# Moving the second affine and the sum into X from GpSimd to VectorE, and keeping the shared expert's output on chip

## The chip, the cores and the metric

One core of one Trainium2 chip runs the whole program in one launch. The metric is the device time of that launch in microseconds (us), lower is better. The engines are TensorE (PE in the rows, its weight loads PEld), VectorE (DVE), ScalarE (ACT), GpSimd (POOL) and the sync engine (SP), which here only issues DMA transfers. SBUF is the on-chip memory that all engines read, PSUM the one that TensorE writes.

## The reference

Two layers, each in the form x = x + LN(layer(LN(x))), on x of 2 x 2048 rows of 128.

```python
# attention layer
h   = performer_attn(x)                  # 16 heads of 8, features of 32, then @ wo
x   = layernorm(x + h, ln1_g, ln1_b)
h2  = gelu(x @ w1 + b1) @ w2 + b2
x   = layernorm(x + h2, ln2_g, ln2_b)
# expert layer
shared      = silu(x @ shared_w1.T) @ shared_w2.T
gate_logits = x @ gate_w.T               # 8 experts
top_k_gates, top_k_idx = top_k(gate_logits, 2); gates = softmax(top_k_gates)
expert_out  = silu(x @ experts_w1[e]) @ experts_w2[e]
out         = shared + sum over the two experts of gate * expert_out
```

The second affine of the title is the gain ln2_g and the bias ln2_b of the last layernorm of the attention layer. What follows it is one more layernorm without gain, whose result is added into x: this is the sum into X.

## The kernel before, in words

The 4096 rows are 8 groups (n = 0 to 7) of 512, and a group is 4 tiles of 128 rows, one row to a partition; so a tile of a group has 128 partitions and 512 columns. Each engine has a program of its own, written out in order, and they wait for each other by semaphores.

- Up to about 172 us: queries, keys, features and the sums over a sequence.
- 172 to about 412 us: `pipeline(stage)`. Every engine calls its own `stage(n, g, k)` for the items k of a group. A step takes all groups in flight, and group n is two items behind group n - 1, so VectorE and GpSimd do odd items of several groups in one step and even ones in the next; two steps make a round, in which every group in flight moves on two items. What an engine does in a round stands in the order of n, the oldest group first.
- 412 to 560 us: 39 blocks of 256 rows, each of one expert. SP loads a block's rows, TensorE multiplies, and GpSimd scatters the results.
- To the end: SP loads the results back, VectorE adds the two experts' rows and the shared output, and takes the last layernorm.

The items that the change touches, in order for a group: VectorE adds the residual and takes statistics (`stats(2)`, item 9), GpSimd makes the root from them (`rstd`, L445 and L449, and `neg_mean`, L519 and L522); ScalarE normalises (L992, item 10); GpSimd applies the affine (L499 times the gain, L501 plus the bias); VectorE takes statistics of that (item 11: L1109 and L1113), GpSimd the root; ScalarE normalises (item 12); GpSimd adds into X (L538); VectorE takes statistics of X (item 13), GpSimd the root (L445 and L449); VectorE normalises X into the packed row PL (L1120, item 14). Then TensorE multiplies with the gate (L819), VectorE picks the two best experts (L1322 to L1342, item 17, with the casts L1333 and L1340), TensorE counts ranks (L828 to L835, item 18), and VectorE makes the slot of each row (L1350 to L1361, item 19; L1350 waits for the count of TensorE's rank products, `s_rt`). GpSimd then scatters the 512 rows, each for two experts, to the DRAM tensor xs at these slots: eight indirect transfers L505 of 128 rows, four in item 20 and four in item 21. VectorE's first affine, for the first layernorm with gain, is the pair L1287 and L1289 on tiles of the same size.

The shared expert: items 23 to 26 are TensorE's L607 to L609 (up), ScalarE's silu (L1037) and TensorE's L853 (down). In item 27 ScalarE waits for L853's count (`s_sd`) and, from the third group on, for the store of two groups before, and copies the product from PSUM to one of two tiles in PK (L1043); in item 28 it issues the store of that tile to the DRAM tensor sh (L1047).

In GpSimd's stage the items of several groups meet: in a round with scatters it does item 20 of the oldest group, then X's sum (item 12) and the affine (item 10) of later ones, then item 21 of the oldest, and after it the root steps of items 13, 11, 9 and 4. After the pipeline SP issues eight stores of filler rows to xs (L381), once VectorE has the counts, then, when all scatters and fillers have landed, the blocks' loads (L393), and behind the eighth of these the eight loads of sh (L398). The block loop begins on TensorE with L873, which waits for ScalarE's last L1043, and on ScalarE with L1059.

The three places in GpSimd's `stage` that the change takes out read:

```python
if k == 10:
    affine(n, s_no[2], NY[n % 2], NY[n % 2], rows_s[:, 3, :], rows_s[:, 4, :], s_n2g, s_y2)
...
if k == 12:
    pool.wait_ge(s_no[3], n + 1)
    eng.tensor_tensor(row(X, n), row(X, n), NY[n % 2], ALU.add).then_inc(s_x1, 1)
```

Of the kernel before, what the change touches and what calls it, by code (L numbers as in the profile page):

```python
# [42 lines left out]
P = 128  # L43
D = 128
B, S = 2, 2048
T = 4
# [32 lines left out]

def build(nc, xs, ys, sh, x, wqkv, wqkT, omT, wo, cols, rows, w1, w2, ew1T, ew2T, gwT, out):  # L80
    x_v = x.rearrange("b (g p t) d -> (b g) p (t d)", p=P, t=T)
# [3 lines left out]
    with ExitStack() as ctx:  # L85
# [138 lines left out]
        SPR = mid[:, 0:SPARE // P * RW].rearrange("p (c w) -> p c w", w=RW)  # L224
        FIL = pq[:, GB * CH * GW - E * 2 * RW:].rearrange("p (e a w) -> p e a w", e=E, a=2)
        half = pq[:, 4 * 2 * GW:]
# [3 lines left out]
        W1S = HT  # L230
        SH = [PK[:, q, :, 0:P] for q in range(2)]
        HS = [[HT[:, c, :] for c in range(EC)], [MID[:, 0, :]] + list(parts(pq, *[GW] * (EC - 1)))]
# [18 lines left out]
        s_ve = sem("var_eps")  # L251
        s_shst = [sem(f"shared_stored{q}") for q in range(2)]
        s_xT, s_xh, s_xl = sem("xn_turned"), sem("xn_hi"), sem("xn_lo")
# [31 lines left out]
        s_ysc = [sem(f"result_scattered{q}") for q in range(UNROLL)]  # L285
        s_shl = sem("shared_loaded")
        s_ya, s_acc, s_bn5, s_mv5, s_ve5, s_nm5, s_no5, s_out = (sem(n) for n in (
# [53 lines left out]
        def _(sp):  # L341
# [46 lines left out]
            for k in range(NBLK):  # L388
                q = k % UNROLL
                row = sp.value_load(ROW[0:1, k:k + 1], min_val=0, max_val=XROWS - BW)  # L390

                wait(sp, s_ysc[q], k // UNROLL * 32)
                sp.dma_start(XS[q], xs[bass.ds(row, BW)].rearrange("(p a) w -> p a w", a=2)).then_inc(s_bx[q], 16)  # L393
                if k == UNROLL - 1:
                    for h in range(2):
                        sp.wait_ge(s_shst[h], 16 * (NG // 2))
                    for n in range(NG):
                        sp.dma_start(SUM[n], sh[n]).then_inc(s_shl, 16)  # L398

# [8 lines left out]
        def _(pool):  # L408
# [85 lines left out]

            def affine(n, s_in, src, dst, gain, bias, s_mid, s_end):

                pool.wait_ge(s_in, n + 1)
                d, u = (v.rearrange("p (t d) -> p t d", t=T) for v in (dst, src))
                eng.tensor_tensor(d, u, gain.unsqueeze(1).to_broadcast([P, T, D]), ALU.mult).then_inc(s_mid, 1)  # L499
                pool.wait_ge(s_mid, n + 1)  # L500
                eng.tensor_tensor(d, d, bias.unsqueeze(1).to_broadcast([P, T, D]), ALU.add).then_inc(s_end, 1)  # L501

            def scatter_rows(g, t):
# [20 lines left out]
            def stage(n, g, k):  # L524
                if k == 4 and n >= GB:
                    rstd(1, n)
                if k == 9:
                    rstd(2, n)
                    neg_mean(2, n)
                if k == 10:  # L530
                    affine(n, s_no[2], NY[n % 2], NY[n % 2], rows_s[:, 3, :], rows_s[:, 4, :], s_n2g, s_y2)
                if k == 11:
                    rstd(3, n)
                    neg_mean(3, n)
                if k == 12:

                    pool.wait_ge(s_no[3], n + 1)
                    eng.tensor_tensor(row(X, n), row(X, n), NY[n % 2], ALU.add).then_inc(s_x1, 1)  # L538
                if k == 7 and n == NG - 1:

                    pool.wait_ge(s_num, 2 * NG)
                    zero_rows(FIL, 3, [[BW, E], [1, 2]], RESULTS, 2)
                if k == 13:
                    rstd(4, n)
                if k == 20:

                    pool.wait_ge(s_cpy, n + 1)
                    hold(s_slot, n + 1, at=5 + g)
                    scatter_rows(g, 0)
                    scatter_rows(g, 1)  # L550
                if k == 21:
                    scatter_rows(g, 2)
                    scatter_rows(g, 3)
# [358 lines left out]
        def _(act):  # L912
# [83 lines left out]
            def stage(n, g, k):  # L996
# [41 lines left out]
                if k == SHARED + 4:  # L1038
                    act.wait_ge(s_sd, n + 1)
                    if n >= 2:  # L1040

                        act.wait_ge(s_shst[n % 2], 16 * (n // 2))
                    A(SH[n % 2], pQKV[:].rearrange("p (c f) -> p c f", c=CH), ACT.Copy).then_inc(s_sh, 1)  # L1043
                if k == SHARED + 5:

                    act.wait_ge(s_sh, n + 1)
                    act.dma_start(sh[n].rearrange("p (c f) -> p c f", c=CH), SH[n % 2]).then_inc(s_shst[n % 2], 16)  # L1047

            pipeline(stage)

            for q in range(2):
                act.wait_ge(s_shst[q], 16 * (NG // 2))

# [38 lines left out]
        def _(dve):  # L1092
# [183 lines left out]
            def stage(n, g, k):  # L1276
# [26 lines left out]
                if k == 9:  # L1303
# [5 lines left out]
                    stats(2, n, R2)  # L1309
                if k == 11:  # L1310
                    hold(s_y2, n + 1, at=3)
                    stats(3, n, NY[n % 2])
                if k == 13:
                    hold(s_x1, n + 1, at=4)
                    stats(4, n, row(X, n))
# [137 lines left out]

            dve.wait_ge(s_shl, 16 * NG)
            for n in range(NG + 2):
# [48 lines left out]
```

## Time and profile before

| | |
|---|---|
| median of 3 runs | 604.86 us (602.97 to 605.91) |
| the profiled execution, its own time | 606.93 us |
| its span | 605.0 us |
| TensorE's granted clock over the span | 0.899 of full speed |
| busy TensorE | 462.4 us, 76% |
| busy VectorE | 299.8 us, 50% |
| busy ScalarE | 260.6 us, 43% |
| busy GpSimd | 270.1 us, 45% |

The span is the time between the first and the last instruction of the profiled execution, and its own time is 1.9 us longer. Busy shares are means over the whole span; no engine is busy all of the time, and which of them holds up the others differs from stretch to stretch. An instruction's line in the rows is the line of the kernel before, even where it is in a helper. In views by engine, an idle time before an instruction stands in brackets, with what ended it; "issue" there means nothing that the profile shows, and "remote" a release that the profile puts down to none of this core's engines and queues.

### The profile page before, as it was taken

What the parts mean: (1) busy time and instruction counts of PE and PEld (TensorE: products, weight loads), DVE (VectorE), ACT (ScalarE), POOL (GpSimd) and SP (SyncE); (2) the same over time, 40 slices, a digit from 0 to 9 for tenths busy, and PEclk for the clock granted to TensorE, in tenths of its full rate; (3) what the DMA queues carried; (4) which work ended last, traced back from release to release, by engine and by line L of the source; (5) the groups of instructions that cost most, each with busy time, mean ns of one, the idle gap of its engine ahead of it and who ended that gap; (6) DMA issues with size and microseconds to landing.
All of it is one profiled execution on the core that took longest, in us unless ns stands there. A gap on an engine that the chain in (4) does not pass through costs nothing.

```text
span 605.0 us, 10616 instructions
## 1 busy us (share of the span) xinstructions
PE 462.4 (76%) x3392; PEld 356.5 (59%) x3392; DVE 299.8 (50%) x1274; ACT 260.6 (43%) x540; POOL 270.1 (45%) x392
## 2 busy tenths in 40 slices
PE   4799999999979998689424765597999999997000
PEld 2577766676654666467214543366998888887000
DVE  5887885786572477995444302300322222231394
ACT  2545444444444556554543312242444444443053
POOL 7200000110001366678878875500566565556492
PEclk9899999999999999999768877787999999999555
DMA  8910010000000000001010221345122222221532
GB/s 274 354 58 18 2 36 1 2 2 1 2 1 0 1 2 0 2 2 36 18 33 27 64 71 57 108 126 173 59 75 74 76 73 85 72 63 42 209 134 87
DMA packets 23221, 38.10 MB, mean 63 GB/s; under 512 B 4384, under 2 KB 14880, under 8 KB 22912
## 3 DMA queue, kind: packets, MB, share of 16 engines
q1 hardware_dynamic: 13248, 23.78, 12.0%
q0 software_dynamic: 4544, 9.45, 4.8%
q10 hardware_dynamic: 5376, 4.20, 2.1%
q8 instruction: 30, 0.49, 0.4%
q14 instruction: 23, 0.19, 0.1%
HBM read 21.74 MB, written 15.66 MB: 62 GB/s over the span
## 4 chain that ended last, share of the span: by engine, by line
PE 57%; DVE 12%; POOL 11%; another core or an unknown queue 6%; issue 5%; ACT 5%; DMA 2%; SPq 0%; POOLq 0%; DVEq 0%; ACTq 0%
PE pPK L609 6%; PE pPQ L891 6%; POOL xs L505 5%; PE pPK L607 3%; PE pPK L608 3%; PE pF L607 3%; PE pKV L684 3%; PE pF L609 3%; PE pF L608 3%; PE pQKV L807 2%; PE pPK L800 2%; PE pQKV L853 2%; PE pF L713 2%; POOL rs L449 2%
## 5 line engine op out<-in xcount | busy, mean ns | idle before, releaser
L578 POOL DMA_INDIRECT ys<-MID,PQT x78 | 75.7, 971 | 24.3 <-issue 24.3
L445 POOL TENSOR_TENSOR ve<-mv,eps 128x4 f32<-128x4 f32 x40 | 8.1, 202 | 166.4 <-DVE mv L1113 166.2
L505 POOL DMA_INDIRECT xs<-PL,SLOT x64 | 62.8, 981 | 19.8 <-issue 19.8
L607 PE MATMUL pPK<-XFH,E1H 128*128 128x512 f16 x32 | 15.5, 486 | 49.5 <-ACT HT L1037 27.0
L1420 DVE TENSOR_SCALAR MID<-pPQ,PQT 128x128 f32<-128x128 f32 x38 | 11.6, 346 | 84.0 <-remote 75.7
L449 POOL TENSOR_TENSOR rs<-ve,halves 128x4 f32<-128x4 f32 x40 | 40.7, 1018 | 3.1
L438 POOL TENSOR_TENSOR held<-halves 128x1 f32<-128x1 f32 x47 | 9.1, 194 | 72.0 <-DVE MID L1420 63.9
L891 PE MATMUL pQKV<-E,HT 128*128 x320 | 39.0, 275 | 0.0
L607 PEld LDWEIGHTS pPK<-XFH,E1H 128*128 128x128 f16 x32 | 3.8, 120 | 58.1 <-ACT HT L1037 30.5
L891 PEld LDWEIGHTS pQKV<-E,HT 128*128 128x128 f32 x320 | 37.3, 192 | 0.2
L891 PE MATMUL pPQ<-E,HT 128*128 x304 | 37.0, 275 | 0.0
L891 PEld LDWEIGHTS pPQ<-E,HT 128*128 128x128 f32 x304 | 35.4, 192 | 0.2
L800 PE MATMUL pPK<-ATX,w_s 128*128 128x512 f32 x64 | 32.8, 638 | 3.2 <-ACT ATX L1012 1.7
L1059 ACT ACTIVATE PK<-pT 128x256 f16<-128x256 f32 x20 | 7.7, 383 | 63.3 <-PE pPK L609 59.3
L1185 DVE TENSOR_REDUCE MX<-pPK 128x16 f32<-128x512 f32 x32 | 21.8, 681 | 25.1 <-PE pPK L609 25.0
L807 PE MATMUL pQKV<-w_s,HT 128*128 128x128 f32 x256 | 32.2, 287 | 0.5 <-ACT HT L1017 0.3
L807 PEld LDWEIGHTS pQKV<-w_s,HT 128*128 128x128 f32 x256 | 30.8, 201 | 0.9 <-ACT HT L1017 0.6
L1017 ACT ACTIVATE HT<-pPK,cols_s 128x512 f32<-128x512 f32 x32 | 21.7, 689 | 21.9 <-PE pPK L800 21.5
L1069 ACT ACTIVATE HT<-pF,wunscale 128x512 f32<-128x512 f32 x40 | 25.9, 687 | 7.9 <-PE pF L609 7.7
L931 ACT ACTIVATE PK<-pPK 128x512 f32<-128x512 f32 x32 | 19.2, 598 | 21.3 <-PE pPK L667 21.3
L938 ACT ACTIVATE PQT<-pF 128x512 f32<-128x512 f32 x32 | 19.2, 599 | 19.1 <-PE pF L707 19.1
L992 ACT ACTIVATE MID<-MID,nm,rs 128x128 f32<-128x128 f32 x64 | 25.7, 480 | 0.5 <-POOL nm L522 0.4
(258 smaller groups left out, 1311.1 us busy)
## 6 DMA issues: line engine op xcount, KB each, us to landing
PQT<-xs SPq DMA_DIRECT2D x39, 132.0 KB
PQT<-in_ew1T SPq DMA_DIRECT2D x1, 2304.0 KB, 9.8
E<-in_ew2T SPq DMA_DIRECT2D x1, 2304.0 KB, 11.6
X<-in_x SPq DMA_DIRECT2D x8, 256.0 KB, 6.4
HT<-in_ew1T SPq DMA_DIRECT2D x8, 256.0 KB, 4.7
sh<-PK ACTq DMA_DIRECT2D x8, 256.0 KB
PQT<-sh SPq DMA_DIRECT2D x8, 256.0 KB, 4.2
PQT<-ys SPq DMA_DIRECT2D x4, 512.0 KB
```

Source lines behind the costliest of these rows:

```text
L449: eng.tensor_tensor(rs[:, j, g, :], ve[:, j, g, :], halves[:], ALU.pow).then_inc(s_rs[j], 1)
L505: eng.indirect_dma_start(xs, bass.IndirectOffsetOnAxis(SLOT[:, g, t, a:a + 1], 0), PL[:, g, t, a, :], None).then_inc(s_scat[g], 16)
L578: eng.indirect_dma_start(ys, bass.IndirectOffsetOnAxis(XS[q][:, t, ID_AT:ID_AT + 1].bitcast(U32), 0), Y[q][:, t, :], None).then_inc(s_ysc[ ...
L607: nc.tensor.matmul(o, a[0], b_[0], start=True, stop=False)
L608: nc.tensor.matmul(o, a[0], b_[1], start=False, stop=False)
L609: return nc.tensor.matmul(o, a[1], b_[0], start=False, stop=stop)
L800: nc.tensor.matmul(pPK[c % 2][:], w1_s[:, c * P:(c + 1) * P], X1T, start=True, stop=True).then_inc(s_up, 1)
L807: m = nc.tensor.matmul(pQKV[:, t * P:(t + 1) * P], HT[:, c, t * P:(t + 1) * P], w2_s[:, c, :], start=(c == 0), stop=(c == FC - 1))
L891: m = nc.tensor.matmul(outs[k % 2][:, t * P:(t + 1) * P], h[:, c, t * P:(t + 1) * P], w[c], start=(c == 0), stop=(c == EC - 1))
L992: s = A(NY[n % 2][:, t * D:(t + 1) * D], src[:, t * D:(t + 1) * D], ACT.Identity, scale=rs[:, j, g, t:t + 1], bias=nm[:, j - 2, g, t:t + 1])
L1069: A(HT[:, k % 2 * 2 + h, :], banks[k % 2 * 2 + h][:], ACT.Silu, scale=wunscale[:]).then_inc(s_si, 1)
L1185: v.tensor_reduce(MX[:, i % 2, 1, :], pPK[i % 2][:].rearrange("p (h m) -> p h m", m=M), AX_X, ALU.max).then_inc(s_mxk, 1)
```

## The change

VectorE gets the affine's two halves ahead of the statistics of item 11, and the sum into X ahead of those of item 13; GpSimd's items 10 and 12 and its helper `affine` go. ScalarE's L1043 writes to SUM[n], the place in the upper half of the tile PQT from which VectorE reads the shared output at the end; the tensor sh, its stores, its loads and the waits for them go, and VectorE's end waits for the copies instead of for the loads. The tile FIL of the filler rows moves to columns 1984 to 4096 of PQT.

```diff
-        FIL = pq[:, GB * CH * GW - E * 2 * RW:].rearrange("p (e a w) -> p e a w", e=E, a=2)
+        FIL = pq[:, 4 * 2 * GW - E * 2 * RW:4 * 2 * GW].rearrange("p (e a w) -> p e a w", e=E, a=2)
-        SH = [PK[:, q, :, 0:P] for q in range(2)]
...
-                if k == UNROLL - 1:
-                    for h in range(2):
-                        sp.wait_ge(s_shst[h], 16 * (NG // 2))
-                    for n in range(NG):
-                        sp.dma_start(SUM[n], sh[n]).then_inc(s_shl, 16)
...
-                if k == 10:
-                    affine(n, s_no[2], NY[n % 2], NY[n % 2], rows_s[:, 3, :], rows_s[:, 4, :], s_n2g, s_y2)
-                if k == 12:
-
-                    pool.wait_ge(s_no[3], n + 1)
-                    eng.tensor_tensor(row(X, n), row(X, n), NY[n % 2], ALU.add).then_inc(s_x1, 1)
...
                 if k == SHARED + 4:
                     act.wait_ge(s_sd, n + 1)
-                    if n >= 2:
-
-                        act.wait_ge(s_shst[n % 2], 16 * (n // 2))
-                    A(SH[n % 2], pQKV[:].rearrange("p (c f) -> p c f", c=CH), ACT.Copy).then_inc(s_sh, 1)
-                if k == SHARED + 5:
-
-                    act.wait_ge(s_sh, n + 1)
-                    act.dma_start(sh[n].rearrange("p (c f) -> p c f", c=CH), SH[n % 2]).then_inc(s_shst[n % 2], 16)
+                    A(SUM[n], pQKV[:], ACT.Copy).then_inc(s_sh, 1)
...
                 if k == 11:
+                    dve.wait_ge(s_no[2], n + 1)
+                    y = NY[n % 2].rearrange("p (t d) -> p t d", t=T)
+                    v.tensor_tensor(y, y, rows_s[:, 3, :].unsqueeze(1).to_broadcast([P, T, D]), ALU.mult).then_inc(s_n2g, 1)
+                    dve.wait_ge(s_n2g, n + 1)
+                    v.tensor_tensor(y, y, rows_s[:, 4, :].unsqueeze(1).to_broadcast([P, T, D]), ALU.add).then_inc(s_y2, 1)
                     hold(s_y2, n + 1, at=3)
                     stats(3, n, NY[n % 2])
                 if k == 13:
+                    dve.wait_ge(s_no[3], n + 1)
+                    v.tensor_tensor(row(X, n), row(X, n), NY[n % 2], ALU.add).then_inc(s_x1, 1)
                     hold(s_x1, n + 1, at=4)
                     stats(4, n, row(X, n))
...
-            dve.wait_ge(s_shl, 16 * NG)
+            dve.wait_ge(s_sh, NG)
```

The lines of the changed kernel are numbered anew. GpSimd before, in the round of the first scatters (held is a scratch column, ve and rs the root, nm the negated mean, MID holds the tile NY):

```order
L519 TENSOR_TENSOR nm<-mv,rs 128x4
L522 TENSOR_TENSOR nm<-zeros,nm 128x4
L438 TENSOR_TENSOR held<-halves 128x1
L505 DMA xs<-PL,SLOT 36608x132 x4
L538 TENSOR_TENSOR X<-X,MID 128x512
L499 TENSOR_TENSOR MID<-MID,rows_s 128x512
L501 TENSOR_TENSOR MID<-MID,rows_s 128x512
L505 DMA xs<-PL,SLOT 36608x132 x4
L445 TENSOR_TENSOR ve<-mv,eps 128x4
L449 TENSOR_TENSOR rs<-ve,halves 128x4
```

GpSimd in the changed kernel, at the same place:

```order
L503 TENSOR_TENSOR nm<-mv,rs 128x4
L506 TENSOR_TENSOR nm<-zeros,nm 128x4
L430 TENSOR_TENSOR held<-halves 128x1
L489 DMA xs<-PL,SLOT 36608x132 x8
L437 TENSOR_TENSOR ve<-mv,eps 128x4
L441 TENSOR_TENSOR rs<-ve,halves 128x4
```

The sum and the affine between the two halves of the scatters are gone, and the eight transfers follow each other; the root steps stand right behind them.

VectorE before, behind the picking of the experts of a group, with the statistics of X (item 13) and of the affine's output (item 11) of later groups:

```order
L1342 TENSOR_SCALAR IDS<-IDS 128x8
L1104 MEMSET held 128x1
L1109 BN_STATS st<-X 128x6 x4
L1104 MEMSET held 128x1
L1113 BN_AGGR mv<-st 128x2 x4
L1104 MEMSET held 128x1
L1109 BN_STATS st<-MID 128x6 x4
```

VectorE in the changed kernel, at the same place:

```order
L1317 TENSOR_SCALAR IDS<-IDS 128x8
L1288 TENSOR_TENSOR X<-X,MID 128x512
L1072 MEMSET held 128x1
L1077 BN_STATS st<-X 128x6 x4
L1072 MEMSET held 128x1
L1081 BN_AGGR mv<-st 128x2 x4
L1281 TENSOR_TENSOR MID<-MID,rows_s 128x512
L1283 TENSOR_TENSOR MID<-MID,rows_s 128x512
L1072 MEMSET held 128x1
L1077 BN_STATS st<-MID 128x6 x4
```

The sum stands in front of the first statistics and the two halves of the affine in front of the second, all on 128x512.

ScalarE before, with the second group's copy of the shared output (L1043, behind the store of the first group; PL is the packed row, TH the gates):

```order
L1047 DMA sh<-PK 512x1x128
L1008 ACTIVATE PL<-PL 128x4x128
L1043 ACTIVATE PK<-pQKV 128x4x128
L1037 ACTIVATE MID<-pPK,wunscale 128x512
L1037 ACTIVATE PQT<-pPK,wunscale 128x512 x3
L1029 ACTIVATE TH<-GA 128x4
```

ScalarE in the changed kernel, at the same place:

```order
L986 ACTIVATE PL<-PL 128x4x128
L1018 ACTIVATE PQT<-pQKV 128x512
L1015 ACTIVATE MID<-pPK,wunscale 128x512
L1015 ACTIVATE PQT<-pPK,wunscale 128x512 x3
L1007 ACTIVATE TH<-GA 128x4
```

The store is gone, and the copy writes to PQT.

## Rows read from the trace of the kernel before

**Rows 1.** Stretches: busy us of PE, PEld, DVE, ACT, POOL, clock, DMA.

```profile
...
215.00:260.00 45.00, 37.23 (x241) 25.84 (x240) 35.91 (x193) 27.36 (x55) 28.63 (x46) 0.96 0.00 1
260.00:341.00 81.00, 49.08 (x310) 36.20 (x309) 43.55 (x297) 36.14 (x73) 67.15 (x89) 0.81 0.09 30
...
```

**Rows 2.** Chain of waits, 200 to 345 us: start, us, piece.

```profile
...
247.61 1.21 DVE I8f L1333
...
260.81 1.17 DVE SLOT L1361
265.93 1.01 POOL rs L449
...
```

**Rows 3.** Order of time on GpSimd, 264 to 342 us: start, length, instruction.

```profile
...
271.32 1.83 POOL L505 DMA_INDIRECT xs<-PL,SLOT  x1 [0.44 <-issue]
...
276.98 1.28 POOL L538 TENSOR_TENSOR X<-X,MID 128x512 f32<-128x512 f32 x1
...
280.98 1.00 POOL L505 DMA_INDIRECT xs<-PL,SLOT  x1 [0.15 <-issue]
...
335.26 1.28 POOL L538 TENSOR_TENSOR X<-X,MID 128x512 f32<-128x512 f32 x1
336.71 0.98 POOL L505 DMA_INDIRECT xs<-PL,SLOT  x1 [0.17 <-issue]
...
```

**Rows 4.** Waits of VectorE, 215 to 266 us: total, times, longest.

```profile
...
DVE st L1109 <- issue: 2.1, 2, 1.5
...
```

**Rows 5.** Groups of VectorE's instructions, 172 to 341 us: busy us, mean ns.

```profile
...
L1289 DVE TENSOR_TENSOR XN<-XN,b 128x512 f32<-128x512 f32 x8 | 5.5, 692 | 0.3
L1287 DVE TENSOR_TENSOR XN<-MID,rows_s 128x512 f32<-128x512 f32 x8 | 5.4, 670 | 0.1
...
```

**Rows 6.** Line L1333: count, ns least/median/most.

```profile
...
L1333 DVE CAST I8f<-I x8: 156/172/1226, 247.6 to 368.0; 128x8 f32<-128x8 uint32 x8
...
```

**Rows 7.** All waits, 340 to 425 us.

```profile
...
ACT PK L1043 <- remote: 32.2, 3, 14.8
...
ACT PK L1059 <- DMA sh<-PK: 2.7, 1, 2.7
...
```

**Rows 8.** Order of time on ScalarE, 330 to 416 us (ACTq: a DMA issue).

```profile
...
349.90 0.52 ACTq L1047 DMA_DIRECT2D sh<-PK  x1
...
365.70 0.60 ACT L1043 ACTIVATE PK<-pQKV 128x512 f32<-128x512 f32 x1 [14.77 <-remote]
...
392.64 0.60 ACT L1043 ACTIVATE PK<-pQKV 128x512 f32<-128x512 f32 x1 [8.81 <-remote]
...
400.93 0.60 ACT L1043 ACTIVATE PK<-pQKV 128x512 f32<-128x512 f32 x1 [3.60 <-PE pQKV L853]
...
411.99 0.60 ACT L1043 ACTIVATE PK<-pQKV 128x512 f32<-128x512 f32 x1 [3.93 <-PE pQKV L853]
...
```

**Rows 9.** Order of time on VectorE, 268 to 366 us.

```profile
...
272.72 0.18 DVE L1350 TENSOR_TENSOR POS<-pF,BASE 128x32 f32<-128x32 f32 x1
...
365.79 0.19 DVE L1350 TENSOR_TENSOR POS<-pF,BASE 128x32 f32<-128x32 f32 x1 [14.13 <-remote]
```

**Rows 10.** Order of time on GpSimd, 342 to 364 us.

```profile
...
343.18 1.03 POOL L505 DMA_INDIRECT xs<-PL,SLOT  x1 [0.17 <-issue]
...
353.45 0.98 POOL L505 DMA_INDIRECT xs<-PL,SLOT  x1 [0.16 <-issue]
...
362.31 0.96 POOL L505 DMA_INDIRECT xs<-PL,SLOT  x1 [0.31 <-issue]
```

**Rows 11.** Order of time on TensorE, 345 to 416 us.

```profile
...
349.54 4.05 PE L853 MATMUL pQKV<-E,HT 128*128 128x128 f32 x32
...
412.84 0.41 PE L873 MATMUL pT<-ident,PQT 128*128 128x128 f32 x2 [0.89 <-ACT PK L1043]
```

**Rows 12.** DMA queues, 351 to 358 us: packets, MB, share.

```profile
...
q10 hardware_dynamic: 528, 0.26, 12.9%
...
```

**Rows 13.** Order of time on SP's queue, 375 to 422 us.

```profile
...
381.39 13.11 SPq L381 DMA_DIRECT2D xs<-PQT  x8
...
```

More of the change, by code:

```diff
@@ L77, with build @@
 assert SPARE % (2 * P) == 0 and E // B <= FC and HID == GW
-def build(nc, xs, ys, sh, x, wqkv, wqkT, omT, wo, cols, rows, w1, w2, ew1T, ew2T, gwT, out):
+def build(nc, xs, ys, x, wqkv, wqkT, omT, wo, cols, rows, w1, w2, ew1T, ew2T, gwT, out):
     x_v = x.rearrange("b (g p t) d -> (b g) p (t d)", p=P, t=T)
@@ L251, in build @@
         s_ve = sem("var_eps")
-        s_shst = [sem(f"shared_stored{q}") for q in range(2)]
         s_xT, s_xh, s_xl = sem("xn_turned"), sem("xn_hi"), sem("xn_lo")
@@ L285, in build @@
         s_ysc = [sem(f"result_scattered{q}") for q in range(UNROLL)]
-        s_shl = sem("shared_loaded")
         s_ya, s_acc, s_bn5, s_mv5, s_ve5, s_nm5, s_no5, s_out = (sem(n) for n in (
@@ L493, in _ @@
             assert count[0] == NCONST, count
[L495 to L501, printed above, removed]
             def scatter_rows(g, t):
@@ L1039, in stage @@
                     act.wait_ge(s_sd, n + 1)
-                    if n >= 2:
-                        act.wait_ge(s_shst[n % 2], 16 * (n // 2))
-                    A(SH[n % 2], pQKV[:].rearrange("p (c f) -> p c f", c=CH), ACT.Copy).then_inc(s_sh, 1)
-                if k == SHARED + 5:
-                    act.wait_ge(s_sh, n + 1)
-                    act.dma_start(sh[n].rearrange("p (c f) -> p c f", c=CH), SH[n % 2]).then_inc(s_shst[n % 2], 16)
+                    A(SUM[n], pQKV[:], ACT.Copy).then_inc(s_sh, 1)
             pipeline(stage)
-            for q in range(2):
-                act.wait_ge(s_shst[q], 16 * (NG // 2))
             banks = [pF[0], pF[1], pPK[0], pPK[1]]
@@ L1499 @@
     ys = nc.dram_tensor("ys", (YROWS, D), mb.dt.float32).ap()
-    sh = nc.dram_tensor("sh", (NG, P, GW), mb.dt.float32).ap()
-    build(nc, xs, ys, sh, *args)
+    build(nc, xs, ys, *args)
     r = run(nc, [feed], core_ids=[0])
```

## The prediction

> **What bounds the kernel now.** I read the table of stretches first, then the chain of waits, then the order of time of one engine after another. The kernel has no single bound. From 215 to 260 us VectorE does 35.91 us of work in 45; from 260 to 341 us GpSimd does 67.15 us in 81 [rows 1]. So the same piece of work is cheap on one engine in the one stretch and dear in the other, and the change moves work between just these two. The chain says the same: up to 265 us it passes VectorE's pieces again and again (two of them, L1333 and L1361, are casts of 8 columns that took 1.2 us), and from 265.93 on it lies on GpSimd [rows 2], which runs four scatters, the sum into X, the two halves of the affine, four more scatters, and then the small root steps, with no gap but those between its own instructions [rows 3].
>
> After 341 us comes a stretch in which no engine is busy, up to 412 us. Here GpSimd issues 32 scatters for the last four groups, and ScalarE's copies of the shared output (L1043) wait 32.2 us in three waits [rows 7]. The releaser is given as "remote": the trace doesn't name it. The block loop of the experts begins when the last such copy is done: L1043 at 411.99 [rows 8], TensorE's L873 at 412.84 [rows 11]. Whatever the change wins must be carried through to that point; behind it, 192 us of loop and end, nothing but SP's eight loads is touched.
>
> **GpSimd gets shorter.** Per group it loses the sum into X and the affine's two halves: from 276.98 to 280.98, 4.0 us; in the last group, with no affine left behind it, 335.26 to 336.71, 1.45 us [rows 3]. From the first scatter on these lie on the path. Three rounds have all three instructions and one the sum alone: 3 x 4.0 + 1.45 = 13.4 us, if VectorE delivers its statistics in time. It has the room: from 260 to 341 us it is busy 43.55 of 81 us [rows 1].
>
> **VectorE gets longer.** The moved instructions do not stand on VectorE before, but their twins do: L1287 and L1289 (the first affine, the same 128x512 tiles, both inputs in SBUF) take 0.670 and 0.692 us [rows 5]. With the step between instructions I take 0.72 each, 2.17 us for three. Up to the first scatter VectorE is the bound, so four rounds pay this: 8.7 us. Two waits of L1109 there, 2.1 us together [rows 4], labelled issue but on statistics of the affine's output, go, since VectorE now makes it itself: 6.6 us are left. After the first scatters the 2.17 us of a round lie under GpSimd's eight scatters, some 10 us; without that cover they would cost the 13.4 us most of their worth, 3 x 2.17 + 0.72 = 7.2. So the pipeline first loses 6.6 and then wins 13.4: 6.8 us at the last sum into X.
>
> **Two engines at once.** Two prices show only when engines overlap. The casts at 247.61 and 260.81 took 1.21 and 1.17 us [rows 2], each while GpSimd ran an affine half; the median of the eight of L1333 is 0.172 [rows 6]. With the affine gone from GpSimd these two stalls should go, 2.0 us, on the path; none of it if the cause is another. On the other side the scatter at 271.32 took 1.83 us instead of 1.00 (that at 280.98) [rows 3], and VectorE's L1287 and L1289 ran under it up to L1350 at 272.72 [rows 9]; it is the first scatter too, which may be the whole reason. If the moved instructions do that to one scatter in each of four rounds, it costs 4 x 0.83 = 3.3 us; if not, nothing. I take half, 1.7. The prices nearly cancel: 0.3 us to the good, with 2.0 better and 3.3 worse as ends. In sum the pipeline ends 7.1 us earlier, and the fifth group's scatters start at 336.1 instead of 343.18 [rows 10].
>
> The Trainium skill has a rule for this (SBUF — State Buffer, "Who interferes with whom"): VectorE and GpSimd share a pair of ports under an exclusive lock, which a cast in a 2-port mode takes, and an instruction with two SBUF inputs only against a GpSimd instruction that reads SBUF; and it infers that making descriptors needs the write side alone. The casts' stalls agree with it. By it the scatter of 1.83 us would be a first use, the 1.7 us nothing, and the sum 8.8 instead of 7.1 us.
>
> **The shared outputs.** Eight stores by ScalarE's queue (256 KB each), ScalarE's waits for them, and eight loads by SP's queue go. One wait is surely saved: behind the last copy ScalarE's first L1059 waits 2.7 us for "sh<-PK" [rows 7], from 412.59 to 415.25; L873, which it needs as well, ended at 413.25 [rows 11], so 2.0 us of it are on the path. The copies stay as long as they are (0.60 us). The loads went beside TensorE's first blocks and held up nothing that the chain shows. The filler tile's new place adds no instruction and no wait.
>
> **What the long waits are decides the rest.** TensorE's L853 of the third group ends at 353.59 (349.54 + 4.05) [rows 11]; the copy that needs it starts at 365.70 [rows 8]. The code suggests that the copy waits for the store that last used its tile, which the change removes. The trace speaks against that: between 351 and 358 us the stores' queue moved 528 packets, 0.26 MB [rows 12], so even the store issued at 349.90, which this copy does not need, was done long before 365.70. And VectorE's L1350, which waits for TensorE and for no store, starts at 365.79, 14.13 us late with the same label [rows 9]. Both came 2.4 us after the eighth scatter of GpSimd's run (362.31 + 0.96 = 363.27) [rows 10]. After the last run no such label appears (400.93, 411.99) [rows 8]. So TensorE's signals arrive late while a run of scatters is on. What the late ones have in common beside the run is a transfer issued by ScalarE's or SP's queue in it: the store at 349.90, one in each later group, and SP's fillers from 381.39 on [rows 8, 13]. L1350 at 272.72, in the midst of the first run, waited for nothing [rows 9], and there was no such issue. Two readings remain: it takes an issue on those queues within a run, and then the stores' going helps; or a long run is enough.
>
> **The cases**, from the profiled execution's 606.93 us, which is 2.07 above the median of the three runs, 604.86; that is taken off at the end.
>
> The stores make signals late, and SP's fillers do so as well (my forecast). The fillers, 13.11 us of issues [rows 13], start as soon as the counts are known, which without late signals falls into GpSimd's last two runs. Four runs of 10.27 us (343.18 to 353.45) [rows 10] from 336.1 end at 376.8 (0.4 less for the gap behind the last); the fifth group's copy follows 2.4 us later, 379.2, and the last copy 19.35 us after it as before (392.64 to 411.99) [rows 8]: 398.5 instead of 411.99. 606.93 - 13.5 - 2.0 = 591.4, by the median's scale **589**.
>
> No signal is late any more: the third group's copy starts at 353.8 - 7.1 = 346.7; two groups follow at 8.3 us (392.64 to 400.93) and three in 19.35: 382.7, which is -29.3 and -2.0: 575.6, median's scale 574. The last scatter has ended at 376.8 then and the blocks' loads can follow within the difference.
>
> A long run is enough, all late signals stay: only 7.1 and 2.0 are won, 597.8, median's scale 596.
>
> **The rivals** are the last two and one that ends on the other side. For "no signal late": no run here has fillers alone, so nothing proves them guilty; against it, the fillers at 381.39 stood in the run whose copy came at 392.64. For "all stay": each late signal stands behind a run of eight; against it, GpSimd's earlier runs. The slower case: GpSimd's runs were broken after four scatters by the sum and the affine; now the first four groups have runs of eight too. If a long run holds TensorE's signals by itself, L1350 of those rounds comes only 2.4 us after the run. From its cast L1361 (260.81) to the root step that follows (265.93) VectorE needs 5.1 us [rows 2], and 0.7 more for the sum that now stands in front: 8.2 us of idle GpSimd, where 4.0 were saved. In two rounds that is 16.4 us on 597.8: 614, median's scale 612; it decides from one such round on (606, no gain). Against it speaks the L1350 at 272.72. That nothing changes would need each saving to be eaten up by chance.
>
> **How the numbers follow.** Forecast 0.34, none late 0.25, all stay 0.26, long runs hold the first groups too 0.12, nothing changes 0.03. 0.5% is 3 us, about what a measurement can tell from no change: the borders are 601.9 and 607.9. Faster holds the first three but 0.06 of the third's upper end: 0.79; same 0.09, the slower rival 0.12. The range: none late without a cost of overlap gives 574 - 1.7 = 572; all stay, with overlap at its dear end (3.6 us more than I took), gives 599.4, and an error of 1.6 in the sums 601. The slower case is left out.
>
> **What the profile after would show.** The sum on VectorE at about 0.69 us; L1333 and L1361 at 0.17 everywhere; the first scatter near 276 and the fifth group's at 336; eight scatters without a break in each run; L1043's long waits gone up to the fillers and one of about ten us there; the first L873 near 399. I am wrong if L1350 in the rounds between 280 and 335 us starts 2 us after a run, or if L1043 still waits three times.

## The result and the profile after

The changed kernel takes 593.88 us (median of 9 runs, 591.59 to 595.88) against 604.91 us before (10 runs, 601.48 to 606.26): a ratio of 0.9827 with a 95% interval of 0.9804 to 0.985. By the ratio it is 10.5 us faster; the forecast was 589 with 572 to 601 as its range. Ratios count only executions within 1.5% of the fastest of their kernel, which matters in one experiment alone, where three of six fall out. The profiled execution took 594.15 us with a span of 592.4 us, 12.6 us shorter than the span before.

First GpSimd's order of time in the changed kernel, with the first scatter, the second group's first and fourth, and the fifth group's first (start, length, instruction):

```profile
...
276.25 1.83 POOL L489 DMA_INDIRECT xs<-PL,SLOT  x1 [0.44 <-issue]
...
294.54 1.05 POOL L489 DMA_INDIRECT xs<-PL,SLOT  x1 [0.41 <-issue]
...
298.44 1.43 POOL L489 DMA_INDIRECT xs<-PL,SLOT  x1 [0.30 <-issue]
...
336.24 1.04 POOL L489 DMA_INDIRECT xs<-PL,SLOT  x1 [0.17 <-issue]
...
```

The first scatter comes at 276.25 instead of 271.32 [rows 3], 4.9 us later, and the fifth group's at 336.24 instead of 343.18 [rows 10], 6.9 us earlier. So the four rounds in between won 11.9 us. The stretches of the changed kernel show the work that went over (busy us of PE, PEld, DVE, ACT, POOL; clock; DMA):

```profile
...
215.00:260.00 45.00, 34.10 (x215) 22.76 (x214) 37.74 (x191) 24.95 (x49) 19.46 (x36) 0.99 0.00 1
260.00:341.00 81.00, 61.23 (x347) 46.11 (x345) 57.65 (x349) 40.55 (x83) 58.96 (x83) 0.77 0.09 30
...
```

Against [rows 1] GpSimd's work falls from 28.63 to 19.46 us and from 67.15 to 58.96, and VectorE's rises from 35.91 to 37.74 and from 43.55 to 57.65. The lines of the cast that took 1.21 us before and of the sum into X (count, ns least/median/most):

```profile
...
L1308 DVE CAST I8f<-I x8: 171/172/172, 250.3 to 362.1; 128x8 f32<-128x8 uint32 x8
...
```

```profile
...
L1288 DVE TENSOR_TENSOR X<-X,MID x8: 679/691/767, 217.6 to 326.6; 128x512 f32<-128x512 f32 x8
...
```

All eight casts now take 0.17 us; the sum takes 0.69.

Then the part that decides. ScalarE's order of time in the changed kernel, from the third group's copy of the shared output to the first block (L1018 was L1043, L1027 was L1059):

```profile
...
359.11 0.60 ACT L1018 ACTIVATE PQT<-pQKV 128x512 f32<-128x512 f32 x1 [7.46 <-remote]
...
372.42 0.60 ACT L1018 ACTIVATE PQT<-pQKV 128x512 f32<-128x512 f32 x1 [6.32 <-remote]
...
385.78 0.60 ACT L1018 ACTIVATE PQT<-pQKV 128x512 f32<-128x512 f32 x1 [9.69 <-remote]
...
394.39 0.60 ACT L1018 ACTIVATE PQT<-pQKV 128x512 f32<-128x512 f32 x1 [3.91 <-PE pQKV L831]
...
405.44 0.60 ACT L1018 ACTIVATE PQT<-pQKV 128x512 f32<-128x512 f32 x1 [3.93 <-PE pQKV L831]
406.75 0.38 ACT L1027 ACTIVATE PK<-pT 128x256 f16<-128x256 f32 x1 [0.70 <-PE pT L851]
...
```

Three waits labelled "remote" stand where they stood [rows 8], 23.5 us in sum instead of 32.2 [rows 7], though no store is left and SP's fillers come only at 374.67, after two of them. The third group's product on TensorE (L831, was L853), and the last scatter of GpSimd's two joined runs:

```profile
...
346.21 4.20 PE L831 MATMUL pQKV<-E,HT 128*128 128x128 f32 x31
351.18 0.27 PE L831 MATMUL pQKV<-E,HT 128*128 128x128 f32 x1 [0.76 <-issue]
...
```

```profile
...
355.38 0.96 POOL L489 DMA_INDIRECT xs<-PL,SLOT  x1 [0.30 <-issue]
...
```

TensorE is through at 351.45, the scatters at 356.34, and the copy starts at 359.11, 2.8 us behind the run, as 2.4 us in [rows 8, 10]. TensorE's order of time shows more in this stretch. The eight small products that count ranks (L806 to L813), which took 0.35 us together a round earlier (333.88 to 334.23), stand 0.7 or 1.4 us apart here, each behind a gap that nothing in the profile explains; the first two and the last:

```profile
...
351.89 0.18 PE L806 MATMUL pF<-OHS,before 128*128 128x32 bf16 x1 [0.45 <-issue]
353.29 0.17 PE L809 MATMUL pF<-OHS,ones_b 128*128 128x24 bf16 x1 [1.22 <-issue]
...
358.90 0.18 PE L813 MATMUL pF<-OHS,ones_b 128*128 128x8 bf16 x1 [0.56 <-issue]
...
```

Then TensorE goes on without gaps, and the copy starts. So beside a long run of scatters TensorE itself can be held up, and not only the news of what it has done. The last copy is at 405.44 instead of 411.99, so of the 6.9 us won in the pipeline 6.55 arrive there.

The rest is won behind it. The store's wait is gone: the first L1027 follows the last copy's start by 1.31 us, 3.26 before. And TensorE makes the first block at another clock. The same stretch, from the first turn to the first product of the second layer, before and after (columns as above; the first number behind the last count is the granted clock, here 0.63 and 1.00):

```profile
...
412.80:422.00 9.20, 6.27 (x30) 4.64 (x31) 1.27 (x3) 3.10 (x6) 0.00 (x0) 0.63 0.67 229
...
```

```profile
...
406.30:411.00 4.70, 3.75 (x31) 3.01 (x32) 1.27 (x3) 2.88 (x6) 0.00 (x0) 1.00 0.01 2
...
```

One of its products, before and after:

```profile
...
416.62 0.42 PE L607 MATMUL pF<-PK,E1H 128*128 128x256 f16 x1
...
```

```profile
...
407.92 0.27 PE L585 MATMUL pF<-PK,E1H 128*128 128x256 f16 x1
...
```

0.42 against 0.27 us: before, TensorE stood waiting from 413.25 to 416.14, and most of the stretch then went at the lower of its two levels, 1.2 GHz; after, it stayed at 2.4 GHz. From the last copy to the first product of the second layer there are 10.0 us before (411.99 to 422.03) and 5.5 after (405.44 to 410.96): 4.5 us won, not the 2.0 of the wait alone. The block loop behind it is 1.4 us shorter in this profile, of which more below. 6.55 + 4.5 + 1.4 and 0.2 in the end make the 12.6 us.

### The profile page after: what moved, and what is told of

Same layout as the page of the kernel before. It is cut to its first block, busy times and chain, and to the rows that moved or that the text cites. A ratio compares the mean times of both kernels' runs of the same rounds, so it can differ in the third digit from the quotient of the medians.

```text
span 592.4 us, 10592 instructions
## 1 busy us (share of the span) xinstructions
PE 468.2 (79%) x3392; PEld 362.2 (61%) x3392; DVE 314.5 (53%) x1298; ACT 261.3 (44%) x540; POOL 244.5 (41%) x368
## 4 chain that ended last, share of the span: by engine, by line
PE 57%; DVE 14%; POOL 9%; issue 7%; ACT 6%; another core or an unknown queue 4%; DMA 1%; POOLq 0%; DVEq 0%; ACTq 0%; SPq 0%
PE pQKV L869 4%; POOL xs L489 4%; PE pPQ L869 4%; PE pPK L587 4%; PE pF L587 4%; PE pPK L585 3%; PE pKV L662 3%; PE pF L585 3%; PE pPK L586 3%; PE pQKV L831 3%; PE pF L586 3%; PE pQKV L785 2%; PE pPK L778 2%; PE pF L691 2%
## 5 line engine op out<-in xcount | busy, mean ns | idle before, releaser
L437 POOL TENSOR_TENSOR ve<-mv,eps 128x4 f32<-128x4 f32 x40 | 9.5, 238 | 212.3 <-DVE mv L1081 211.9
L441 POOL TENSOR_TENSOR rs<-ve,halves 128x4 f32<-128x4 f32 x40 | 42.4, 1059 | 3.1
L778 PE MATMUL pPK<-ATX,w_s 128*128 128x512 f32 x64 | 34.5, 668 | 7.1 <-ACT HT L995 5.3
L1395 DVE TENSOR_SCALAR MID<-pQKV,PQT 128x128 f32<-128x128 f32 x40 | 12.2, 345 | 50.4 <-remote 30.7
L785 PE MATMUL pQKV<-w_s,HT 128*128 128x128 f32 x256 | 35.2, 303 | 0.3 <-ACT HT L995 0.3
L785 PEld LDWEIGHTS pQKV<-w_s,HT 128*128 128x128 f32 x256 | 34.0, 218 | 0.6 <-ACT HT L995 0.6
L995 ACT ACTIVATE HT<-pPK,cols_s 128x512 f32<-128x512 f32 x32 | 21.8, 689 | 23.5 <-PE pPK L778 23.2
L1037 ACT ACTIVATE HT<-pPK,wunscale 128x512 f32<-128x512 f32 x38 | 24.5, 687 | 7.6 <-PE pPK L587 5.7
L778 PEld LDWEIGHTS pPK<-ATX,w_s 128*128 128x128 f32 x64 | 11.8, 206 | 25.7 <-ACT HT L995 15.6
## 6 DMA issues: line engine op xcount, KB each, us to landing
E<-in_ew2T SPq DMA_DIRECT2D x1, 2304.0 KB, 10.4
```

What stands on the lines that cost most here:

```text
L441: eng.tensor_tensor(rs[:, j, g, :], ve[:, j, g, :], halves[:], ALU.pow).then_inc(s_rs[j], 1)
L778: nc.tensor.matmul(pPK[c % 2][:], w1_s[:, c * P:(c + 1) * P], X1T, start=True, stop=True).then_inc(s_up, 1)
L785: m = nc.tensor.matmul(pQKV[:, t * P:(t + 1) * P], HT[:, c, t * P:(t + 1) * P], w2_s[:, c, :], start=(c == 0), stop=(c == FC - 1))
L995: A(HT[:, c, :], pPK[c % 2][:], ACT.Gelu, bias=cols_s[:, 2 + c:3 + c]).then_inc(s_ge, 1)
L1037: A(HT[:, k % 2 * 2 + h, :], banks[k % 2 * 2 + h][:], ACT.Silu, scale=wunscale[:]).then_inc(s_si, 1)
L1395: s = v.tensor_scalar(Y[q][:, t, :], (pQKV, pPQ)[k % 2][:, t * P:(t + 1) * P], XS[q][:, t, GATE_AT:GATE_AT + 1], None, ALU.mult)
```

## The experiments

Three theories run through the expectations. S is the forecast's: stores (and fillers) within a run of scatters make TensorE's signals late. R is its rival: the run alone does. K says that a short gap before the first block costs more than itself by TensorE's clock. Each time of the kernel before is one measured beside it on the same chip.

**One part at a time.** The first kernel (vector_only below) is the one before with only the moved instructions, the second (onchip_only) with only the copies to SUM:

```diff
-                    affine(n, s_no[2], NY[n % 2], NY[n % 2], rows_s[:, 3, :], rows_s[:, 4, :], s_n2g, s_y2)
-                    eng.tensor_tensor(row(X, n), row(X, n), NY[n % 2], ALU.add).then_inc(s_x1, 1)
...
+                    dve.wait_ge(s_n2g, n + 1)
+                    v.tensor_tensor(y, y, rows_s[:, 4, :].unsqueeze(1).to_broadcast([P, T, D]), ALU.add).then_inc(s_y2, 1)
...
+                    v.tensor_tensor(row(X, n), row(X, n), NY[n % 2], ALU.add).then_inc(s_x1, 1)
```

```diff
-                    A(SH[n % 2], pQKV[:].rearrange("p (c f) -> p c f", c=CH), ACT.Copy).then_inc(s_sh, 1)
-                    act.dma_start(sh[n].rearrange("p (c f) -> p c f", c=CH), SH[n % 2]).then_inc(s_shst[n % 2], 16)
+                    A(SUM[n], pQKV[:], ACT.Copy).then_inc(s_sh, 1)
```

> The kernel before with the affine and the sum on VectorE alone; the stores, their waits and the loads of the shared output stay. If a run of scatters alone makes TensorE's signals late (theory R): the pipeline's 6.9 us come as in the full change, ScalarE's last wait for the store and the slower first block stay; 604.9 - 6.9 = 598, the waits of L1043 as long as before. If the stores make them late (theory S): runs without a break hold no more than before, 598 too, since the stores are still there. If the two parts of the change need each other (theory N): no gain, 604 or more.

> The kernel before with only the copies to SUM: no stores, no loads, the affine and the sum on GpSimd. R: the three long waits of L1043 stay near 32 us in sum; what goes is the 2.0 us wait for the last store and the lower clock of the first block behind it, 4.5 us: 600.4. S: the three waits fall to one of some 10 us at the fillers and the time falls by 13 us or more, to 591 or less.

The first took 601.01 us against 605.86, ratio 0.9924 (0.99 to 0.9947); the second 604.76, ratio 0.997 (0.9952 to 0.9989). So each part wins by itself, 4.6 and 1.8 us by the ratios, both less than either theory gave them. What S needs is refuted by the second: ScalarE's copies there, third to fifth group, without any store:

```profile
...
365.55 0.60 ACT L1032 ACTIVATE PQT<-pQKV 128x512 f32<-128x512 f32 x1 [15.03 <-remote]
...
377.48 0.60 ACT L1032 ACTIVATE PQT<-pQKV 128x512 f32<-128x512 f32 x1 [7.15 <-remote]
...
392.28 0.60 ACT L1032 ACTIVATE PQT<-pQKV 128x512 f32<-128x512 f32 x1 [9.03 <-remote]
...
```

31.2 us of waiting, as with the stores. In the first kernel the last wait before the block loop is still there, in ScalarE's first L1045 (L1059 before):

```profile
...
410.37 0.38 ACT L1045 ACTIVATE PK<-pT 128x256 f16<-128x256 f32 x1 [2.66 <-DMA sh<-PK]
...
```

The long waits are there as well, four of them now (8.27, 8.48, 6.16 and 8.35 us, 31.3 in sum), since the second group's copy waits too. Its fifth group's scatters start at 335.61, 7.6 us earlier than before, but the last copy at 407.11, only 4.9 us earlier, so 2.7 us of the gain are lost in the stretch of the late copies.

The two ratios make 6.4 us together, the whole change 10.5. Up to the first product of the second layer the profiles nearly add up: 6.1 and 3.4 us against 11.1 for both. The remainder lies in the block loop, which none of the edits touches. From that product to the last block's result it took 138.3 us before, 136.9 after, 140.2 and 139.7 in these two, and between 137.3 and 140.6 in the profiles of the other experiments. That spread follows no edit that I can name; what sets it stays open, and with it most of the 4 us by which the parts fall short of the whole.

**Stores put back.** The changed kernel with stores of SUM that nobody reads:

```diff
                     A(SUM[n], pQKV[:], ACT.Copy).then_inc(s_sh, 1)
+                if k == SHARED + 5:
+                    act.wait_ge(s_sh, n + 1)
+                    act.dma_start(sh[n], SUM[n]).then_inc(s_shst[n % 2], 16)
```

> The changed kernel with eight stores added on ScalarE's queue, from SUM to a DRAM tensor that nobody reads; nothing waits for them but VectorE's end. R: the same time as the changed kernel, 593 to 595, and the waits of L1018 as long. S: stores in the runs make signals late again, 3 us slower or more, 597 to 604.

It took 598.04 us (4 runs, 595.69 to 601.95), ratio 0.9891 (0.9853 to 0.9928) to before. By the time S would have it, but the profile doesn't bear S out: the three waits of the copies are 15.23, 7.14 and 9.04 us, the same 31.4 us as without any store in onchip_only, and the first block's first product of the second layer comes at 409.17, earlier than the changed kernel's 410.96. What is longer is the block loop, 140.0 us. Whether the stores cost anything is left open; that they don't cause the late signals is shown by onchip_only.

**Scatters out of the way.** The changed kernel, with the last four groups' scatters behind the whole shared expert:

```diff
                 if k == 20:
+                    if n >= GB:
+                        pool.wait_ge(s_sd, NG)
                     pool.wait_ge(s_cpy, n + 1)
```

> The changed kernel, in which GpSimd scatters the last four groups only after TensorE has done the shared expert of all eight. R: with no scatter in the way none of L1018's waits from the third group on is longer than 4 us, the copies follow each other at 5 to 8 us, the last comes near 375 to 383 us instead of 405; the scatters then end near 420 and the first block comes 15 to 22 us later than in the changed kernel, 608 to 616. If the late signals have nothing to do with scatters (theory O): L1018 still waits three times for 6 us or more.

One run, 618.26 us, since the scatters now end at 420.9. ScalarE's third and last copies, and GpSimd's first late scatter:

```profile
...
348.07 0.60 ACT L1020 ACTIVATE PQT<-pQKV 128x512 f32<-128x512 f32 x1 [2.80 <-PE pQKV L833]
...
379.99 0.60 ACT L1020 ACTIVATE PQT<-pQKV 128x512 f32<-128x512 f32 x1 [3.93 <-PE pQKV L833]
...
```

```profile
...
380.39 1.03 POOL L489 DMA_INDIRECT xs<-PL,SLOT  x1 [0.16 <-issue]
...
```

From the third group on no copy waits longer than 3.93 us, and the last is done at 380.6 instead of 406.0: this is what the late signals cost, 25 us on the shared expert's path. Without scatters beside it, none of L853's signals is late. Theory R holds in so far; theory O (nothing to do with scatters) falls.

**Pauses in the runs.** If a run of scatters holds TensorE's signals, does it need the end of all scatters, or only a breath? GpSimd makes root steps on a scratch tile in seven places: between the two halves of each of the last four groups, and between these groups:

```diff
+            def pause(m):
+                for _ in range(m):
+                    paused[0] += 1
+                    pool.wait_ge(s_pz, paused[0] - 1)
+                    eng.tensor_tensor(PZ[:], eps[:, 0, :], halves[:], ALU.pow).then_inc(s_pz, 1)
...
                     scatter_rows(g, 1)
+                    if n >= GB:
+                        pause(2)
                 if k == 21:
                     scatter_rows(g, 2)
                     scatter_rows(g, 3)
+                    if GB <= n < NG - 1:
+                        pause(2)
```

> The changed kernel with pauses on GpSimd: in the last four groups it makes two root steps on a scratch tile, some 2.2 us, after every four scatters. Theory R2, a backlog that builds up over some 6 us of scatters and drains in a pause: the waits of L1018 labelled remote shrink to 1 to 3 us, the copies follow each other at 8 to 10 us and the last comes at 385 to 395 us; GpSimd's last scatter ends near 398, the loads land 2 to 3 us later, and the first block starts near 401 instead of 406: 5 us faster than the changed kernel, 589. Theory R1, a signal is held until the whole run of the program's scatters is over, short pauses or not: each copy comes later by the pauses in its way, the last at 412 or more, 600 or more.

> The same with four root steps, some 4.5 us, in each of the seven pauses. R2: the copies come as TensorE allows, the last by 390 us, but the last scatter now ends near 414 and the first block starts at 417, 10 us slower than the changed kernel, 604. R1: the copies wait for it as well, 610 or more.

> The changed kernel with one root step, 1.1 us, in each of the seven pauses. R2 with a backlog that drains within 1 us: the last copy by 385 us, the last scatter ends at 383.5 instead of 390.9 and the first block starts near 388; 7 us faster than with two steps, 578. If 1.1 us is too short for the backlog: waits of L1018 of 5 us and more come back, the last copy after 393, 585 to 592.

> One root step only between the two halves of each of the last four groups, none between groups, so that stretches of eight scatters stay. R2: the waits are longer than with seven pauses, some 2 to 5 us, and the last scatter ends near 380; 578 to 586. R1 or a backlog that needs more than one pause in ten us: as the changed kernel, 590 to 594.

With two steps it took 585.29 us against 602.73 before, ratio 0.9705 (0.9675 to 0.9736), where R1 (a signal is held until the whole run is over) asked for 600 or more, so R1 falls for these runs; with four 601.07, ratio 0.996 (0.9934 to 0.9986), for then the scatters end at 405.6 and hold up the blocks; with one 580.47 against 606.03, ratio 0.9574 (0.9554 to 0.9593). That last is the fastest kernel of this study, 4.3% faster than the kernel before, while the changed kernel has 0.9827. Its pause, its last scatter and its copies:

```profile
...
338.60 1.04 POOL L493 TENSOR_TENSOR PZ<-eps,halves 128x4 f32<-128x4 f32 x1
...
380.76 0.96 POOL L499 DMA_INDIRECT xs<-PL,SLOT  x1 [0.30 <-issue]
...
```

```profile
...
348.77 0.60 ACT L1032 ACTIVATE PQT<-pQKV 128x512 f32<-128x512 f32 x1 [3.58 <-issue]
...
358.03 0.60 ACT L1032 ACTIVATE PQT<-pQKV 128x512 f32<-128x512 f32 x1 [3.08 <-PE pQKV L845]
...
382.64 0.60 ACT L1032 ACTIVATE PQT<-pQKV 128x512 f32<-128x512 f32 x1 [4.52 <-PE pQKV L845]
...
```

```profile
...
386.07 0.41 PE L865 MATMUL pT<-ident,PQT 128*128 128x128 f32 x2 [4.07 <-DMA PQT<-xs]
...
```

A pause of 1.04 us after every four scatters is enough: no copy waits for as much as 5 us, the last comes 22.8 us earlier than in the changed kernel, and TensorE's first turn now waits for the block's load, that is, for the scatters. GpSimd does 7.3 us more work, and by the ratios the kernel is some 15 us faster for it. With pauses in the middle of the groups only, the time was between 582.75 and 592.39 us. The median of the six is 591.63, 0.976 of before; the ratio of 0.9684 (0.9635 to 0.9733) counts three of them. The profile, of one of the other three (592.02 us), shows one wait of the old kind, the fourth group's copy:

```profile
...
375.21 0.60 ACT L1030 ACTIVATE PQT<-pQKV 128x512 f32<-128x512 f32 x1 [10.79 <-remote]
...
```

So with stretches of eight scatters the long wait can come, and the times lie far apart; what decides it within such a stretch, these runs don't say: inconclusive between R2 and R1.

**The same pauses in the kernel before.** This separates them from the change:

```diff
                     scatter_rows(g, 1)
+                    if n >= GB:
+                        pause(2)
...
                     scatter_rows(g, 3)
+                    if GB <= n < NG - 1:
+                        pause(2)
```

> The kernel before with two root steps in each of the seven pauses and nothing else changed: stores, waits and loads of the shared output stay. R2: the three waits of 32.2 us in sum fall below 10, the last scatter ends near 397.5, the first block starts near 403 instead of 412.8, 10 us faster than the kernel before, 595. S: the stores keep the signals late, 603 or more.

593.96 us against 606.03, ratio 0.9788 (0.9753 to 0.9823): about as much as the whole change, with every store still there. Its copies, third, fourth and last group:

```profile
...
353.35 0.60 ACT L1057 ACTIVATE PK<-pQKV 128x512 f32<-128x512 f32 x1 [2.85 <-PE pQKV L867]
...
363.38 0.60 ACT L1057 ACTIVATE PK<-pQKV 128x512 f32<-128x512 f32 x1 [3.99 <-PE pQKV L867]
...
389.44 0.60 ACT L1057 ACTIVATE PK<-pQKV 128x512 f32<-128x512 f32 x1 [3.93 <-PE pQKV L867]
...
```

S falls a second time. One long wait is left that is not a copy's: VectorE's for a rank count, 4.93 us up to 356.15, 2.65 us behind the product's end.

**The gap before the first block.** The changed kernel with four copies on ScalarE between its last copy and the first block:

```diff
+            act.wait_ge(s_sh, NG)
+            for c in range(4):
+                A(HT[:, c, :], SUM[NG - 1], ACT.Copy).then_inc(s_dly, 1)
+            act.wait_ge(s_dly, 4)
             hi_block(0)
```

> The changed kernel with four copies of 128x512 between ScalarE's last copy of the shared output and its first L1027 of the block loop, 2.4 us in which TensorE has nothing to do. If such a gap costs more than itself because TensorE's clock falls (theory K, as the first block of the kernel before reads): the first block's products take 0.42 instead of 0.27 us, and the time is 2 to 2.4 us for the gap and 2.5 for the block worse, 598.5. If the gap only costs itself: 596.

> The changed kernel once more, beside the others on the same chip, for a second profile: 592 to 596. All theories say the same of the pipeline; its block loop, 137 us from the first product of the second layer to the last result in the first profile, is either 137 again or 140 as in the experiments with one part of the change.

The gap gave 596.07 us, the changed kernel on the same chip 593.20 (ratios 0.9883 and 0.9838, with intervals of 0.9849 to 0.9917 and 0.9792 to 0.9884 that overlap). The first block did run slower, a product taking 0.42 us:

```profile
...
407.66 0.42 PE L586 MATMUL pF<-PK,E1H 128*128 128x256 f16 x1
...
```

From the last copy to the first product of the second layer it took 8.2 us. But the changed kernel's second profile shows 7.0 instead of 5.5, with no gap; there the clock fell in the midst of the block (the same stretch, granted clock 0.72):

```profile
...
402.00:408.00 6.00, 5.07 (x30) 3.86 (x30) 1.27 (x3) 2.87 (x6) 0.00 (x0) 0.72 0.01 1
...
```

So the clock can be lower at this place without the gap. The inserted gap of 2.4 us cost 1.2 to 2.7 us in this stretch and 2.9 us in the medians, about itself; the further 2.5 us that K asks for are not shown. With the store's wait there are two profiles, 10.0 us before and 8.8 in vector_only; without it five with the same blocks behind, 5.5, 7.0, 7.0 (onchip_only), 5.5 (stores put back) and 5.5 (pauses in the middle only): 3.3 us apart on the average.

## Why the prediction came out as it did

The range held the time, and the sign was right. The likeliest case was the wrong one.

**The pipeline: the mechanism right, two terms off.** 7.1 us were forecast at the fifth group's scatters, 6.9 came. VectorE's four rounds cost 4.9 us at the first scatter, against 6.6 - 2.0 = 4.6; the casts' two stalls are gone as said; GpSimd's rounds then gave 11.9 us, against 13.4 - 1.7 = 11.7. In eight of nine profiles of kernels with the moved instructions, the fifth group's scatters start between 332.51 and 336.24 (340.25 in the ninth), in the three without between 342.81 and 343.18; single executions differ by 3.7 us and more, so the agreement to 0.2 us is partly luck. It is luck in the terms, too. The 13.4 is 1.1 too high: between two scatters GpSimd leaves 0.30 us in any case, so the scatter that stands at 280.98 could at best have come at 277.27, and a round saves 3.7 us (the last 1.2) instead of 4.0 (1.45), 12.3 in all. The 1.7 for overlap was too high as well, as follows, and the two errors nearly cancel. Nor does all of this gain reach the time: vector_only, with these instructions alone, won 4.6 us.

**Two engines at once: the sign right, the size a little high.** The first scatter takes 1.83 us in the changed kernel as well, and 1.83 in onchip_only, each time beside VectorE's first affine: first use or overlap, this stays open. Beside the moved instructions some scatters grew: 1.43 instead of 0.96 us at 298.44 under the sum (298.35), 0.27 us at 314.49, 0.1 twice, 0.95 us in all, where 1.7 were taken. The Trainium skill (SBUF — State Buffer, "Who interferes with whom") infers that an instruction with two SBUF inputs leaves descriptor making alone, since that needs the write side; the trace shows 0.95 us in one profile and, in the second profile of the same kernel, one scatter 0.09 us longer. In the other profiles of kernels with the moved instructions it is between 0.1 and 1.2 us. So the effect is about 1 us or less on the 31 us that the first four groups' 32 scatters take, nearer to the nothing of that inference than to the 1.7 taken. A scatter also reads its rows' places from SLOT in SBUF; whether the rest comes from that, no run separates.

**The store's wait: its size was off.** 2.0 us were forecast; this pair of profiles shows 4.5, and seven profiles 3.3 on the average; by time, onchip_only with this part alone won 1.8 us (0.7 to 2.9). The term lacked the clock: the first block had a granted clock of 0.63 before and 1.00 after, a product 0.42 instead of 0.27 us. That the wait is what lowers it was not shown, since the second profile of the changed kernel has 0.72.

**The long waits: this step failed.** "The stores make signals late, and SP's fillers do so as well" was the likeliest case. By the prediction's own sign, L1043 waiting three times, it was wrong. In its place: the scatters alone do it. Without a store the waits stay (onchip_only, 31.2 us); without a scatter they vanish (2.8 to 3.9 us each); with the stores and pauses of 2.1 us in the runs the copies' long waits vanish too (the kernel before with pauses). That L1350 at 272.72 waited for nothing was no evidence for S: it stood 1.4 us into its run, while L853's signal at 353.59 stood 10.4 us into its. What I put down to an issue at 349.90 goes with the length of the run. The rival "a long run is enough" was then the case that came, and its 597.8 us on the profile's scale was 3.7 too high: 2.5 of the first block, 1.4 of the block loop and 0.2 of the end, less 0.5 that the pipeline's gain lost on its way to the last copy.

**The slower rival: its mechanism came, its price did not, here.** The first four groups have runs of eight now, and these hold TensorE's signals too. In the first of them TensorE turned a packed row (L592, L614 before) up to 283.76; ScalarE, which waited for it with the label "remote", started at 288.36, 1.4 us behind the run's end at 286.94. Before, the same turn ended at 277.21 and its reader started at 277.81. Another signal is late behind the fourth group's run, which ended at 334.55; VectorE's order of time in the changed kernel (L1325 was L1350):

```profile
...
338.30 0.19 DVE L1325 TENSOR_TENSOR POS<-pF,BASE 128x32 f32<-128x32 f32 x1 [0.99 <-remote]
...
```

3.7 us behind the run, where 2.4 were assumed. But the steps on GpSimd that would have waited were done: between 276 and 341 us no GpSimd instruction waits for VectorE, as VectorE is through with a round's statistics before the run of scatters ends. It can come otherwise with the same runs of eight. In the profile with pauses in the middle only, ScalarE waited 9.56 us in the second run, until 305.68, and in the third VectorE waited five times for its own results, 0.4 to 1.2 us each, from 316.2 to 321.0; GpSimd then waited for VectorE:

```profile
...
323.12 0.55 POOL L439 TENSOR_TENSOR ve<-mv,eps 128x4 f32<-128x4 f32 x1 [3.65 <-DVE mv L1093]
...
```

This is the profile whose fifth group's scatters start at 340.25. The kernel with the scatters out of the way shows the same once, with 2.22 us at 320.03.

What is not settled is why GpSimd's scatters hold TensorE's signals, and in two of thirteen profiles VectorE's own: these runs show only that they do, that the copies' long waits came with runs of eight and more, and that a break of 1.0 us after every four ends them.

## What to carry to other kernels

When an engine's product is long finished and its reader still waits, with a label that names nobody, look at what else runs at that moment and how the wait ends: here, in all but one of 23 long waits of the copies, it ended 0.2 to 2.8 us behind a run of scatters, and a break of 1 us after every four of them was worth more than the change itself. Move two-input elementwise work from GpSimd to VectorE where GpSimd is the bound, and charge VectorE with it where VectorE is. And read the granted clock of the stretch behind a wait of TensorE, too, before the wait is priced by its length alone.

## What the runs showed of the hardware

TensorE's semaphore signals were up to 12 us late (353.59 to 365.70, before) beside a run of eight or sixteen indirect scatters of 128 rows from GpSimd's queue, and in the profiles before and after every wait labelled "remote" between 200 and 412 us was for a product of TensorE; without scatters the same copies waited 2.8 to 3.9 us, TensorE's own time. In such a run TensorE's small products stood 0.7 or 1.4 us apart, and in two profiles VectorE waited 0.4 to 1.2 us for its own results. Breaks of 1.04 us after every four scatters ended the copies' long waits, and the kernel with them is the fastest here, 580.47 us. A cast of eight columns on VectorE (L1333) took 1.2 us beside a half of the 128x512 affine on GpSimd, and 0.17 in all eight cases once the affine was gone.
